# Even and odd frequencies apart in the folding and the inverse transform, and a weight job's scale made by GpSimd

### What does this kernel compute?

```python
x = x + attn(layernorm(x));  x = x + ffn(layernorm(x))      # 32 x 2048 x 1024, float32
def attn(x):                       # adds its own input: x + values_hat
    q, k, v = x @ Wq.T, x @ Wk.T, x @ Wv.T
    fk, fq, fv = rfft(k), rfft(q), rfft(v)                   # over the 1024 features
    fk, fq = fk / (abs(fk) + 1e-8), fq / (abs(fq) + 1e-8)
    return x + irfft(cumsum(fk * fv, axis=-2) * conj(fq))    # cumsum over the 2048 rows
def ffn(x):                        # w_gate, w_up: 2816 x 1024, w_down: 1024 x 2816
    return fp4_linear(silu(fp4_linear(x, w_gate)) * fp4_linear(x, w_up), w_down)
# fp4_linear rounds input and weight, in blocks of 16, to the grid 0, .5, 1, 1.5, 2, 3, 4, 6
# times the block's scale, max(max|x| / 6, 1e-12)
```

### Which lines change?

The table is split into even and odd frequencies. An even frequency has the same value at feature e and e + 512, an odd one the opposite value, so the table has 512 rows; VectorE forms sums and differences of the two halves of a weight, and each half of the frequencies is folded from one of them. The inverse makes the even and the odd part of only 512 features, each from half of the spectrum, and x2 adds and subtracts them. The scale 2/1024 moves into the matrices of the running sum. The pass in which GpSimd scaled x by 1 + 1/sigma and shifted it goes into x2, which has three operations instead of one. In a weight job GpSimd makes the scale and, as a power of -1, its inverse, between the maximum and the division on VectorE; the loop's maximum is moved ahead of the layer norm's statistics. The 8 jobs ahead of the loop are interleaved with the folding of Wq and Wv. The carry of a tile is issued after the next projection of k.

```diff
-    e = np.arange(1024, dtype=np.int64)
+    e = np.arange(512, dtype=np.int64)
+    f = np.concatenate([np.arange(0, 512, 2), np.arange(1, 512, 2)]).astype(np.int64)
...
     def x2(v, t):
         i = t % NXA
+        ev, od = inv_dst(t)[:, 0:512], inv_dst(t)[:, 512:1024]
+        x = x_sb[i]
+        x3 = x[:].rearrange("p (h n) -> p h n", h=2)
         v.wait_ge(s_inv, t + 1)
-        v.wait_ge(s_xa, t + 1)
-        v.scalar_tensor_tensor(x_sb[i][:], inv_dst(t)[:], INV_N2, x_sb[i][:], ALU.mult,
+        v.wait_ge(s_xln, t + 1)
+        v.wait_ge(s_rs, 4 * t + 4)
+        v.scalar_tensor_tensor(x3, x3, rp1[:, i:i + 1],
+                               ev.unsqueeze(1).broadcast_to((128, 2, 512)), ALU.mult,
                                ALU.add).then_inc(s_x2, 1)
+        v.wait_ge(s_x2, 3 * t + 1)
+        v.scalar_tensor_tensor(x[:, 0:512], x[:, 0:512], nmn[:, i:i + 1], od, ALU.add,
+                               ALU.add).then_inc(s_x2, 1)
+        v.scalar_tensor_tensor(x[:, 512:1024], x[:, 512:1024], nmn[:, i:i + 1], od, ALU.add,
+                               ALU.subtract).then_inc(s_x2, 1)
...
-            g.tensor_scalar(x_sb[i][:], x_sb[i][:], rp1[:], nmn[:], ALU.mult,
-                            ALU.add).then_inc(s_xa, 1)
...
+        def wq_inv(j):
+            nbk = jobs[j][3] // 16
+            sd = qsd[j % 2]
+            g.wait_ge(s_qz, QZ * j + 1)
+            if j >= 2:
+                g.wait_ge(s_qs, j - 1)
+            g.tensor_scalar(sd[:, 0:nbk], qbm[:, 0:nbk], SCALE_UP / 6.0, SCALE_UP * 1e-12,
+                            ALU.mult, ALU.max).then_inc(s_qi, 1)
+            g.wait_ge(s_qi, 2 * j + 1)
+            g.tensor_tensor(qinv[:, 0:nbk], sd[:, 0:nbk], mone[:].broadcast_to((128, nbk)),
+                            ALU.pow).then_inc(s_qi, 1)
...
         for i in range(NT + 2):
...
+            for j in jobs_of(i):
+                wq_inv(j)
             if i >= 3:
                 xstore(g, i - 3)
             if 1 <= i and i + 1 < NT:
-                stats_xa(i + 1)
+                ln_scale(i + 1)
...
+            v.tensor_tensor(We[r][:, c * D:(c + 1) * D], wf[i % 3][:, 0, :], wf[i % 3][:, 1, :],
+                            ALU.add).then_inc(s_we, 1)
+            v.tensor_tensor(Wo[r][:, c * D:(c + 1) * D], wf[i % 3][:, 0, :], wf[i % 3][:, 1, :],
+                            ALU.subtract).then_inc(s_wo, 1)
...
+        for j in range(NPRE):
+            wq_max(j)
+            wfold(4 + j)
+            if j == 1:
                 lnstat(0)
-            if i == 22:
+            if j == 3:
                 lnstat(1)
-            wcast(i)
-        v.wait_ge(s_aT, 16 * 8)
+            wq_div(j)
+            wq_b(j)
+        v.wait_ge(s_aT, 16 * 4)
...
         for i in range(NT + 1):
             if i >= 3:
                 x2(v, i - 3)
+            js = jobs_of(i)
+            for j in js:
+                wq_max(j)
             if 1 <= i and i + 1 < NT:
                 lnstat(i + 1)
...
             for j in js:
-                wq_a(j)
+                wq_div(j)
             if i >= 1:
                 wmul(i - 1)
...
-            for kk in range(8):
-                for hh in range(2):
+            for hh, blocks in enumerate(((0, 1, 4, 5), (2, 3, 6, 7))):
+                for kk in blocks:
                     mm = pe.matmul(dst[:, hh * 512:(hh + 1) * 512], wT[r][:, kk, :],
-                                   A16[:, kk * D + hh * 512: kk * D + (hh + 1) * 512],
-                                   start=(kk == 0), stop=(kk == 7))
+                                   A16[:, kk * 512:(kk + 1) * 512],
+                                   start=(kk == blocks[0]), stop=(kk == blocks[3]))
...
             proj(i, "k", PSA[(4 * i) % 3], s_k)
+            if i >= 2:
+                carry(i - 2)
...
-            if i >= 1:
-                carry(i - 1)
```

More of the change, by code:

```diff
@@ L31, in host_consts @@
         return _CONST_CACHE
-    e = np.arange(1024, dtype=np.int64)
[L33 to L36, removed]
+    e = np.arange(512, dtype=np.int64)
+    f = np.concatenate([np.arange(0, 512, 2), np.arange(1, 512, 2)]).astype(np.int64)
+    fc = np.concatenate([f, [512]])
+    mc = ((256 - np.outer(e, fc) + 512) % 1024) - 512
+    ms = ((-np.outer(e, f[1:]) + 512) % 1024) - 512
     mc[mc == -512] = 0
     ms[ms == -512] = 0
-    MF = np.concatenate([mc, ms[:, 1:512]], axis=1).astype(np.int16)
+    MF = np.concatenate([mc, ms], axis=1).astype(np.int16)
     t = np.arange(128)
-    U = (t[:, None] <= t[None, :]).astype(np.float16)
+    U = ((t[:, None] <= t[None, :]) * (2.0 / 1024.0)).astype(np.float16)
     _CONST_CACHE.update(MF=MF, U=U)
@@ L58, in build @@
     h_wd = nc.dram_tensor("wd", [D, DFF], F32, kind="ExternalInput").ap()
-    h_mf = nc.dram_tensor("mf", [D, D], I16, kind="ExternalInput").ap()
+    h_mf = nc.dram_tensor("mf", [D // 2, D], I16, kind="ExternalInput").ap()
     h_u = nc.dram_tensor("u", [128, 128], F16, kind="ExternalInput").ap()
@@ L75, in build @@
     mhalf = SB("mhalf", [128, 1])
+    mone = SB("mone", [128, 1])
     NXA = 6
@@ L81, in build @@
     rsn = SB("rsn", [128, 1])
-    nmn = SB("nmn", [128, 1])
-    rp1 = SB("rp1", [128, 1])
+    nmn = SB("nmn", [128, NXA])
+    rp1 = SB("rp1", [128, NXA])
     qbm = SB("qbm", [128, 64])
     qinv = SB("qinv", [128, 64])
-    qsd = SB("qsd", [128, 64])
+    qsd = [SB(f"qsd_{r}", [128, 64]) for r in range(2)]
     st2 = [SB(f"st2_{r}", [128, 12]) for r in range(2)]
@@ L104, in build @@
         S1 = lambda n, s, d=F32: scope1.enter_context(nc.sbuf_tensor(n, s, d))
-        F16b = S1("f16b", [128, 8 * D], F16)
-        W16a = S1("w16a", [128, 8 * D], F16)
-        wraw = [S1(f"wraw_{i}", [128, D]) for i in range(3)]
+        F16b = S1("f16b", [128, 4 * D], F16)
+        We = [S1("we_0", [128, 4 * D], F16)]
+        Wo = [S1("wo_0", [128, 4 * D], F16)]
+        wf = [S1(f"wf_{i}", [128, 2, D]) for i in range(2)]
+        qnp = S1("qnp", [128, D], F16)
     WgT = SB("wgT", [128, 8 * DFF], F16)
@@ L112, in build @@
         G16 = {k: SA(f"g16_{k}", [128, 8 * D], F16) for k in "kqv"}
-        A16 = SA("a16", [128, 8 * D], F16)
+        A16 = SA("a16", [128, 8 * 512], F16)
+        wf.append(SA("wf_2", [128, 2, D]))
         x_sb = [SA(f"x_{i}", [128, D]) for i in range(NXA)]
@@ L123, in build @@
             SP_ = lambda n, s, d=F32: scopeP.enter_context(nc.sbuf_tensor(n, s, d))
-            W16b = SP_("w16b", [128, 8 * D], F16)
+            We.append(SP_("we_1", [128, 4 * D], F16))
+            Wo.append(SP_("wo_1", [128, 4 * D], F16))
             angb = [SP_(f"angb_{r}", [128, D]) for r in range(2)]
@@ L180, in build @@
     s_mf = [SEM(f"mf{i}") for i in range(4)]
-    s_wraw = [SEM(f"wraw{i}") for i in range(3)]
-    s_w16, s_gpe, s_g, s_r16 = map(SEM, ("w16", "gpe", "g", "r16"))
+    s_wf = [SEM(f"wf{i}") for i in range(3)]
+    s_we, s_wo, s_gpe, s_g, s_r16 = map(SEM, ("we", "wo", "gpe", "g", "r16"))
     s_aT = SEM("aT")
@@ L186, in build @@
     s_st = [SEM(f"st{i}") for i in range(NXA)]
-    s_bn, s_rs, s_xln, s_xa = map(SEM, ("bn", "rs", "xln", "xa"))
+    s_bn, s_rs, s_xln = map(SEM, ("bn", "rs", "xln"))
     s_xlT = [SEM(f"xlT{r}") for r in range(2)]
@@ L194, in build @@
     s_qz = SEM("qz")
+    s_qs = SEM("qs")
+    s_qi = SEM("qi")
     s_qT = [SEM("qT0"), SEM("qT1")]
@@ L213, in bc, with by_half, qnb @@
         return ap.unsqueeze(2).broadcast_to((128, n, 16))
+    def by_half(ap):
+        return ap.rearrange("p (h g f) -> p g h f", h=2, g=2)
+    QZ, QM = 4, 2
+    def qnb(j):
+        return qnp if j < NPRE and j % 2 == 1 else qn
     def nst(j, r):
@@ L304, in xstore @@
     def xstore(g, t):
-        g.wait_ge(s_x2, t + 1)
+        g.wait_ge(s_x2, 3 * t + 3)
         g.dma_start(h_x2[row(t):row(t) + 128, :], x_sb[t % NXA][:]).then_inc(s_st[t % NXA], 16)
@@ L332, in xnorm @@
         else:
-            s.wait_ge(s_qz, 7 * NW)
+            s.wait_ge(s_qs, NW)
         s.activation(xf[:], xr[t % NX][:], ACT.Identity, bias=nm2[t % 2][:],
@@ L473, in gu @@
         if n < 2:
-            pe.wait_ge(s_x2, NT - 2 + n)
+            pe.wait_ge(s_x2, 3 * (NT - 2 + n))
         elif n == 2:
@@ L497, in down @@
             else:
-                pe.wait_ge(s_x2, NT)
+                pe.wait_ge(s_x2, 3 * NT)
             for gk in range(22):
@@ L540, in qload @@
             if j >= 2:
-                sp.wait_ge(s_qz, 7 * (j - 2) + 4)
+                sp.wait_ge(s_qz, QZ * (j - 2) + QM)
             sp.dma_start(qraw[j % 2][:, 0:wid],
@@ L547, in qtrans @@
             r = j % 2
-            sp.wait_ge(s_qz, 7 * j + 7)
+            sp.wait_ge(s_qs, j + 1)
             if m == "g":
@@ L573, in sync, with wload @@
         sp.dma_start(u16[:], h_u).then_inc(s_u, 16)
[L574 to L584, removed]
+        def wload(i):
+            ki, c = divmod(i, 4)
+            if i >= 3:
+                sp.wait_ge(s_wo, i - 2)
+            src = (h_wk, h_wq, h_wv)[ki].rearrange("(h e) d -> e h d", h=2)
```

(134 more changed lines are left out.)

9 lines of the change are left out of this document (3 added, 6 removed).

### What did one profiled run look like?

How to read it: one execution, slowest core, us unless ns; L and a number is a source line. 1 busy time by engine, 2 the same in 40 slices (tenths; PEclk the granted TensorE clock), 3 DMA queues, 4 the chain that set the end, 5 groups by cost and what they waited for, 6 DMA issues and landing times.

```text
span 3003.9 us, 44152 instructions; the slowest of 8 cores (2992.3 to 3003.9 us)
## 1 busy us (share of the span) xinstructions
PE 2867.4 (95%) x13688; PEld 1339.2 (45%) x13688; DVE 2579.3 (86%) x3778; ACT 990.9 (33%) x1059; POOL 651.9 (22%) x787
## 2 busy tenths in 40 slices
PE   6789999999999996999999999999999999999998
PEld 2334444444444442444444444444444444444443
DVE  4589999999999966888888988888888988898885
ACT  3366666667666661111111111111111111111110
POOL 0255555555455540000000000000000000000000
PEclk9999999999999997999999999999999999999999
DMA  8667766667777755232222232322232232322321
GB/s 248 136 155 176 172 154 158 147 149 172 155 166 170 161 134 177 72 72 76 71 69 78 65 76 71 70 75 72 70 78 70 71 78 63 77 70 71 75 65 44
DMA packets 566057, 325.38 MB, mean 108 GB/s; under 512 B 519104, under 2 KB 519104, under 8 KB 564800
## 3 DMA queue, kind: packets, MB, share of 16 engines
q1 hardware_dynamic: 544944, 241.81, 37.2%
q0 software_dynamic: 19728, 78.65, 6.7%
q10 hardware_dynamic: 1152, 2.10, 0.2%
HBM read 127.96 MB, written 78.64 MB: 69 GB/s over the span
## 4 chain that ended last, share of the span: by engine, by line
PE 70%; DVE 8%; issue 8%; ACT 6%; POOL 5%; DMA 3%; SPq 0%; DVEq 0%; ACTq 0%; POOLq 0%
PE psd L501 20%; PE psa L480 20%; PE psa L483 20%; PE psa L902 7%; PE psa L938 2%; POOL uu L654 2%; ACT uu L728 1%; DVE qbm L221 1%; POOL q L663 1%; DVE w L832 1%; PE psa L891 1%; ACT uu L739 1%; ACT uu L737 1%; ACT uu L735 1%; ACT nn L743 1%
## 5 line engine op out<-in xcount | busy, mean ns | idle before, releaser
L480 PE MATMUL psa<-wgT,xqT 128*128 128x512 f16 (+1 forms) x3072 | 1088.7, 362 | 21.3 <-DVE hf L397 15.1
L483 PE MATMUL psa<-wuT_sb,xqT 128*128 128x512 f16 (+1 forms) x3072 | 1085.3, 362 | 0.0
L344 ACT ACTIVATE sil<-psa 128x512 f32<-128x512 f32 (+1 forms) x384 | 215.5, 562 | 1412.7 <-PE psa L483 1406.7
L501 PE MATMUL psd<-wdT_sb,hqT 128*128 128x512 f16 x2816 | 620.3, 380 | 4.8 <-DMA hqT<-hq 4.8
L480 PEld LDWEIGHTS psa<-wgT,xqT 128*128 128x128 f16 x3072 | 301.2, 98 | 339.6 <-issue 27.0
L483 PEld LDWEIGHTS psa<-wuT_sb,xqT 128*128 128x128 f16 x3072 | 301.2, 98 | 316.2 <-issue 3.6
L501 PEld LDWEIGHTS psd<-wdT_sb,hqT 128*128 128x128 f16 x2816 | 276.0, 98 | 325.5 <-issue 8.1
L311 POOL DMA_DIRECT2D out<-xr x64 | 39.7, 620 | 1236.6 <-DVE xr L418 1216.4
L397 DVE TENSOR_TENSOR hf<-sil,psa 128x512 f32<-128x512 f32 (+1 forms) x384 | 245.2, 638 | 45.9 <-ACT sil L344 45.6
L938 PE MATMUL psa<-a,wT 128*128 128x512 f16 x1008 | 229.5, 381 | 12.6 <-DMA wT<-w 12.6
L229 DVE TENSOR_TENSOR hn<-hf,hiv 128x1024 f16<-128x1024 f32 (+1 forms) x192 | 218.3, 1137 | 20.7 <-DVE hiv L227 0.9
(11 more groups left out here) (86 smaller groups left out, 3149.9 us busy)
## 6 DMA issues: line engine op xcount, KB each, us to landing
x<-x SPq DMA_DIRECT2D x64, 512.0 KB, 5.8
x2spill<-x POOLq DMA_DIRECT2D x64, 512.0 KB, 6.3
xr<-x2spill SPq DMA_DIRECT2D x64, 512.0 KB, 3.4
out<-xr POOLq DMA_DIRECT2D x64, 512.0 KB, 3.0
qraw<-wu SPq DMA_DIRECT2D x22, 512.0 KB, 4.9
qraw<-wg SPq DMA_DIRECT2D x22, 512.0 KB, 5.0
qraw<-wd SPq DMA_DIRECT2D x16, 512.0 KB, 4.9
wuT<-qT SPq DMA_DIRECT2D x22, 256.0 KB, 2.8
```

The source lines that it names most:

```text
L344: s.activation(sil[n % 3][:, 0:w], PSF(n)[:, 0:w], ACT.Silu).then_inc(s_sil, 1)
L480: pe.matmul(PSF(n)[:, 0:w], xqT[r][:, kk, :], WgT[:, kk * DFF + o: kk * DFF + o + w], start=(kk == 0), stop=(kk == 7))
L483: mm = pe.matmul(PSF(n)[:, 512:512 + w], xqT[r][:, kk, :], WuT[:, 8 * o + kk * w: 8 * o + (kk + 1) * w], start=(kk == 0), stop=(kk == 7))
L501: mm = pe.matmul(PSD[:, hh * 512:(hh + 1) * 512], hqT[r][:, gk, :], WdT[:, gk * D + hh * 512: gk * D + (hh + 1) * 512], start=(gk == 0), s ...
```

### How long did it take before?

| what | value |
| --- | --- |
| time, median of 3 runs | 3025.04 us (3024.07 to 3026.58) |
| profiled execution: time, span of the slowest core | 3005.43 us, 3003.9 us |
| busy TensorE, VectorE, ScalarE, GpSimd | 2867.4, 2579.3, 990.9, 651.9 us |
| mean granted TensorE clock of the cores | 0.987 to 0.990 |

### What happened to the run time?

Change in run time: +14.7%.

The changed kernel took 3517.47 us (median of 4 runs, 3461.75 to 3845.51) against 3025.81 us for the kernel before on the same chip. The ratio is 1.147, with a 95% interval of 1.140 to 1.153: slower by about 15%, and far outside the predicted range. The profiled execution took 3461.75 us, its slowest core 3460.2 us. In some executions the cores of one die run at a lower granted clock and take longer (in the longest here 0.78 against 0.88): the ratio uses the executions without that (3461 to 3484 us of the changed kernel), and of the last two experiments, from a chip on which the kernel before took 3101.37 us at the least, tile lengths are compared and not times.

A forecast was written before the change was run, and what follows sets the result against it. TensorE was taken to bound the attention loop, then VectorE at 14.6 us a tile. About 0.9 us over 61 tiles (55 us) and 30 us of prologue make 85 us: 3025 less 85 is 2940 us, range 2880 to 3015.

The forecast's parts named there:

- Likeliest case: Attention loop: VectorE loses block scale and reciprocal, about 1.2 us; GpSimd's inverse is given no cost; kernel 2940 us.
- The rival's price: GpSimd in the loop: power on 64 columns takes some 10 us, tile passes 17 us, kernel about 3120 us; slower 0.18.
- TensorE bounds the loop: Attention loop: 8 fewer inverse matmuls take TensorE from 14.7 to 12.9 us a tile; VectorE limits at 14.6 us.
- Terms of VectorE's sum: VectorE in the loop: loses about 1.2 us, gains two residual operations of 0.65 us each, stays near 14.2 us a tile.
- Prologue: Ahead of the loop: eight weight jobs spread among the folds let the loop start some 30 us earlier.

The follow-up runs named there:

- the last two experiments: Changed kernel with VectorE's own reciprocal, plus either one-input GpSimd addition (3042.6 to 3271.86 us) or residual's second and third operations on 16 columns (3007.88 to 3126.46 us).

### Why was the prediction wrong?

The main cause of the measured outcome is one instruction: the power of -1 that GpSimd takes of 64 block scales, 10.56 us each time in the loop. With that instruction alone exchanged for a multiplication on the same columns (0.29 us) the kernel took 3035.97 us instead of 3461 to 3484 us; with the power alone put into the kernel before, that took 3502.3 us.

- *Likeliest case: GpSimd makes the inverse at little cost.* This is the step that failed: the sum has no term for GpSimd's inverse. The only row was a power (of -0.5) on one column, 832 ns on average, and the prediction put 10 us for 64 columns into a rival with a chance of 18% instead of into the sum. The trace of the changed kernel shows 10.60 us for 64 columns and 8.04 us for 48, and half the columns took 5.50 us: 0.16 us a column, with little fixed. The one-column row can't show that: it took 0.57 us in the changed kernel and is mostly its start.
- *The rival's price, 17 us a tile and 3120 us.* The mechanism was right, the size was not. It added the power to GpSimd's other work, and indeed that is 17.8 us. But the tile is 22.6 us, because GpSimd works in program order and sits in a ring with ScalarE: behind the power come the layer norm's scale, then ScalarE's 4.1 us of normalising, copying and squaring, and GpSimd waits 4.3 us for that. What mattered was the whole ring and not the engine's sum. And the loop, which was to start 30 us earlier, started 42 us later, as eight powers stand one behind the other ahead of it.
- *TensorE bounds the loop, and 1.8 us off it make VectorE the limit at 14.6 us a tile.* This failed too, and hides behind the power. With VectorE's own reciprocal in place of the power, and all else of the change, the kernel took 3061.99 us, 1.7% more than before, with a tile of 16.47 us against 15.31 us. VectorE was busy 564 of 600 us there and TensorE 485. In the kernel before, VectorE was at 550 of 600 us: the shares of TensorE (571) and VectorE were close. The saved matmuls bought nothing: without the power the tile is the 7.54 us from VectorE's layer norm statistics to GpSimd's sum of squares and what VectorE does from there to the next statistics, and there the residual update got two operations more.
- *Terms of VectorE's sum.* The residual update was put at 1.2 + 2 x 0.65 us and takes 1.27 + 0.75 + 0.74 = 2.76 us. When the two added operations were shortened by 1.04 us, the tile fell by 1.01 us. Moving scale and reciprocal away was to give 1.2 us and gave 0.37 us a tile, measured without the power. Behind this is a wait that a sum of busy times doesn't show: one of VectorE's 0.42 us sums takes 2 us or more, because it ends only after GpSimd's sum of squares. That starts 7.54 us after VectorE's statistics, whether VectorE makes scale and reciprocal in between or not; without them the hold was 2.04 instead of 1.59 us. The kernel before had such holds too: a division of 1.23 us took 2.83 us in some tiles. So they are part of the 14.2 us a tile that the prediction took for VectorE's work.
- *Left out: the place of the maximum.* The change also moved the weight job's maximum, 1.2 us on VectorE, from behind the layer norm's statistics to ahead of them, out of the stretch that VectorE has to wait out anyway. That this lengthens the tile is argued from the order of the operations and not shown, as no run puts it back.
- *Prologue.* With VectorE's own reciprocal instead of the power the loop started 15 us earlier than in the kernel before, with the multiplication by a constant 18 us, instead of 30 us. With VectorE's reciprocal the chain of work ahead of the loop still holds five transposes of a job's result, of 7.3 to 9.6 us each, and a load of a weight of 6.9 us.

Together the change was to give 85 us. With the power exchanged for a multiplication, 18.5 us were gained ahead of the loop and 49.8 us lost in it, measured on the spans.

### What carries over to other kernels?

A function has to be priced at the width at which it is used. Here one column of GpSimd's power, 0.57 us, is mostly its start, and 64 columns are 10.60 us. If the trace has no row at that width, the price belongs into the range and not into a remote rival. A long operation at the head of an in-order queue delays everything that its ring of waits runs through, so the tile is the ring's length (22.6 us here) and not the busiest engine's sum (17.8 us of GpSimd). And where two engines are close (95% and 92% here), look in the chain for what an operation waits for and who waits for it before work is moved: VectorE's scale and reciprocal cost 0.95 us and gave back 0.37, because they stood in a stretch that another wait covered, while the residual's added operations were paid in full.

### What did the runs show of the hardware that was not expected?

- GpSimd's power costs 5.50, 8.04 and 10.60 us on 32, 48 and 64 columns; a multiplication on 64 columns there takes 0.29 us, and VectorE's reciprocal 0.55 us. The Trainium skill (Perfetto Trace Analysis, GPSIMD Engine Instruction) warns that GpSimd spans in a profile aren't reliable and that start-to-start spacing should be used. Here both agree: the next instruction starts 10.52 us after the power.
- VectorE's half-precision sum with both operands in SBUF ended 0.28 us after the GpSimd sum that had begun before it, at 2.03 instead of 0.42 us, while a product with one operand in PSUM, which had begun 0.53 us before the GpSimd sum, kept its 1.22 us. The Trainium skill (SBUF — State Buffer, SBUF: two separate sides) says that VectorE operations with two SBUF inputs and GpSimd share a port pair as an exclusive lock, held for the whole instruction. The trace agrees for the two-input GpSimd sum.
- With GpSimd adding a constant to the squares instead, an operation with one input, three VectorE operations ended inside its span, the first two of them sums with both operands in SBUF, and a fourth 0.27 us after it. GpSimd's operation took 3.04 us where a one-input pass over 1024 columns took 1.19 us in the kernel before. So there both sides lost time, and a lock held for the whole instruction doesn't describe it; how the two take turns was not isolated.
